# A fused layer with quantised products and routed experts: the calls on four engines put in a new order

## What was changed

The same calls are made in another order, on VectorE, ScalarE, GpSimd and TensorE. The calls of fill stand at other places and have other counts; one of them waits for the first batch's row scales to have been moved. At the end of TensorE's list last_out_high and last_out_low change places; last_add on VectorE stays as it was, with the low part added first. No function is altered. The diff is whole, with its indentation taken out; its parts belong, in order, to GpSimd (two), ScalarE (two), VectorE (three) and TensorE (three).

```diff
@@ -434,20 +434,20 @@
 root1(2)
 rstd1(3)
 shift1(3)
+gate_w(0)
 norm1(3)
-gate_w(0)
+round1(0, 0)
+gate_w(1)
+gate_w(2)
 round1(0, 1)
-gate_w(1)
-round1(0, 0)
+round1(1, 0)
 root1(3)
-round1(1, 0)
-more_consts()
-gate_w(2)
+gate_w(3)
 round1(1, 1)
+round1(2, 0)
+row_part(0)
 round1(2, 1)
-round1(2, 0)
 act_product(0)
-gate_w(3)
 round1(3, 1)
 root2(0)
 round1(3, 0)
@@ -455,21 +455,21 @@
 act_product(2)
 root2(1)
 root2(2)
-row_part(0)
-row_part(1)
+more_consts()
 act_product(3)
 round2(0)
 root2(3)
+scales_out(0)
 round2(1)
-scales_out(0)
-scales_out(1)
+row_part(1)
 row_part(2)
 row_part(3)
+scales_out(1)
 scales_out(2)
 round2(2)
-scales_out(3)
 round2(3)
 rstd2(0)
+scales_out(3)
 norm2(0, 0)
 norm2(0, 1)
 rstd2(1)
@@ -626,26 +626,26 @@
 
 norm1(1)
 norm1(2)
+scale1(0, 0)
 scale1(0, 1)
-scale1(0, 0)
+scale1(1, 1)
 scale1(1, 0)
-scale1(1, 1)
 scale1(2, 1)
-quantise1(0, 1)
 scale1(2, 0)
 quantise1(0, 0)
+quantise1(0, 1)
 quantise1(1, 0)
 quantise1(1, 1)
 move_row1(0)
+quantise1(2, 0)
 move1(0)
 scale1(3, 1)
+quantise1(2, 1)
 scale1(3, 0)
-quantise1(2, 1)
-quantise1(2, 0)
+silu(0)
+move1(1)
+quantise1(3, 1)
 move_row1(1)
-silu(0)
-quantise1(3, 1)
-move1(1)
 move1(2)
 quantise1(3, 0)
 move_row1(2)
@@ -653,37 +653,37 @@
 silu(2)
 scale2(0)
 move1(3)
+tanh_gates()
 move_row1(3)
 scale2(1)
 silu(3)
 quantise2(0)
 scale2(2)
-tanh_gates()
 quantise2(1)
 scale2(3)
 move2(0)
+quantise2(2)
 move2(1)
-quantise2(2)
 quantise2(3)
 square2(0)
 move2(2)
 square2(1)
 move2(3)
-split_high(0, 0)
 square2(2)
 square2(3)
 gelu_table()
+split_high(0, 0)
+split_high(0, 1)
 first_turned()
-split_high(0, 1)
+split_high(1, 0)
+split_high(1, 1)
 gelu(0, 0)
 hidden_high(0, 0)
 gelu(0, 1)
 hidden_high(0, 1)
+half_logits()
 turned(1)
-half_logits()
-split_high(1, 0)
 turned(2)
-split_high(1, 1)
 gelu(1, 0)
 hidden_high(1, 0)
 gelu(1, 1)
@@ -1068,65 +1068,65 @@
 aggr(0)
 var(0)
 bn(1)
+norm1(0)
 aggr(1)
+amax_w(0)
 var(1)
-norm1(0)
-amax_w(0)
 bn(2)
 guard_w(0)
 aggr(2)
-amax_x(0)
+mean_eps(0)
 recip_w(0)
 var(2)
+amax_w(1)
+amax_x(0)
+guard_w(1)
 floor_w(0)
 product_w(0)
-amax_w(1)
+recip_w(1)
 ratio1(0)
-guard_w(1)
 amax_w(2)
-recip_w(1)
 amax_x(1)
 floor_w(1)
+product_w(1)
 guard_w(2)
-product_w(1)
+ratio1(1)
 recip_w(2)
-ratio1(1)
-bn(3)
 amax_x(2)
 floor_w(2)
+centre_w()
 product_w(2)
+bn(3)
 ratio1(2)
 aggr(3)
-centre_w()
+amax2(0, 0)
+var(3)
+amax_w(3)
+guard2(0, 0)
 amax2(0, 1)
-var(3)
-amax2(0, 0)
+recip2(0, 0)
 guard2(0, 1)
-guard2(0, 0)
+amax2(1, 0)
 recip2(0, 1)
-mean_eps(2)
-amax2(1, 0)
-recip2(0, 0)
-amax_w(3)
+amax2(1, 1)
 guard2(1, 0)
+guard2(1, 1)
 guard_w(3)
-amax2(1, 1)
 recip2(1, 0)
+recip2(1, 1)
 recip_w(3)
-guard2(1, 1)
+amax2(2, 0)
 amax_x(3)
-recip2(1, 1)
+guard2(2, 0)
+mean_eps(3)
+floor_w(3)
 product_w(3)
-floor_w(3)
+recip2(2, 0)
 ratio1(3)
 amax2(2, 1)
-mean_eps(1)
-damax()
-amax2(2, 0)
 guard2(2, 1)
 recip2(2, 1)
-guard2(2, 0)
-recip2(2, 0)
+damax()
 dguard()
 gate_up(0, 0)
 drecip()
@@ -1134,12 +1134,12 @@
 guard2(3, 1)
 recip2(3, 1)
 gate_up(0, 1)
+dfloor()
 amax2(3, 0)
 guard2(3, 0)
-dfloor()
-mean_eps(0)
+amax3(0)
+mean_eps(1)
 recip2(3, 0)
-amax3(0)
 ratio2(0)
 gate_up(1, 0)
 gate_up(1, 1)
@@ -1156,75 +1156,75 @@
 gate_up(3, 1)
 amax4(1)
 guard4(1)
+amax3(3)
 recip4(1)
-amax3(3)
 ratio2(3)
 amax4(2)
 guard4(2)
 recip4(2)
 amax4(3)
-mean_eps(3)
 guard4(3)
 recip4(3)
 add_x(0)
+lmax_(0)
 add_x(1)
-lmax_(0)
+prio_(0)
 lmax_(1)
-prio_(0)
+pmax_(0)
+mean_eps(2)
+onehot_(0)
 prio_(1)
-pmax_(0)
+token(0)
 pmax_(1)
-onehot_(0)
+loc_(0)
+hot0_(0)
+hotc_(0)
 onehot_(1)
-token(0)
-token(1)
-loc_(0)
-hotc_(0)
-loc_(1)
-hot0_(0)
+add_x(2)
 hot0_(1)
-add_x(2)
 lmax_(2)
 add_x(3)
 prio_(2)
 lmax_(3)
+token(1)
 pmax_(2)
 prio_(3)
 onehot_(2)
+loc_(1)
 pmax_(3)
+norm2(2, 1)
 onehot_(3)
-norm2(2, 1)
 hot0_(2)
+token(2)
+norm2(3, 1)
 hot0_(3)
-norm2(3, 1)
+token(3)
 loc_(3)
 loc_(2)
-token(2)
-token(3)
 hotc_(1)
 hotc_(2)
 hotc_(3)
 first_turned()
 gather_index()
+relative_logits()
+split_low(0, 1, 0, 2)
 scatter_index()
+ovr()
 split_low(0, 0)
-ovr()
-split_low(0, 1, 0, 2)
 hidden_low(0, 0)
 split_low(0, 1, 2, 2)
 slot_scales()
+expert_in(1)
 hidden_low(0, 1)
-expert_in(1)
-relative_logits()
+split_low(1, 0)
 expert_in(2)
 softmax()
+hidden_low(1, 0)
 expert_in(3)
-hidden_low(1, 0)
-split_low(1, 0)
+slot_gates_out()
+expert_add(0)
+hidden_low(1, 1)
 split_low(1, 1)
-slot_gates_out()
-hidden_low(1, 1)
-expert_add(0)
 for e in range(2, E):
     if e > 2:
         expert_add(e - 2)
@@ -1467,59 +1467,60 @@
 fill(3, 0, 6)
 fill(3, 0, 8)
 turn_x(0)
+fill(3, 0, 8)
 turn_x(1)
-mean_w()
-fill(3, 0, 3)
 fill(3, 0, 2)
 turn_x(2)
+mean_w()
+fill(3, 0, 2)
+turn2(0, 0)
 turn2(0, 1)
-turn2(0, 0)
+turn2(1, 1)
 turn2(1, 0)
-fill(3, 0, 2)
 fill(3, 0, 4)
-turn2(1, 1)
+turn2(2, 0)
+turn_x(3)
 turn2(2, 1)
-turn_x(3)
 rows1(0)
 turn3(0)
-turn2(2, 0)
 rows1(1)
 product1(0)
 turn2(3, 1)
+turn3(1)
 turn2(3, 0)
-rows1(2)
-turn3(1)
 turn3(2)
 product1(1)
+rows1(2)
 product1(2)
 rows1(3)
 turn3(3)
+pe.wait_ge(row1_moved, 1)
+fill(0, 1, 2)
 turn4(0)
 product1(3)
 fill(0, 1, 3)
 turn4(1)
 fill(1, 1, 6)
+turn4(2)
 turn5(0)
-fill(2, 1, 3)
-turn4(2)
+fill(2, 1, 2)
+turn4(3)
 turn5(1)
-turn4(3)
 product2(0)
 product2(1)
 turn5(2)
-fill(3, 1, 1)
 turn5(3)
 positions(0)
+product2(2)
 positions(1)
-product2(2)
 product2(3)
 sort(0)
 sort(1)
-index(0)
 positions(2)
 positions(3)
 sort(2)
 sort(3)
+index(0)
 index(1)
 index(2)
 index(3)
@@ -1527,21 +1528,21 @@
 hidden(0, 1)
 scales()
 expert_out(0, 0)
+slots_turn(1)
 expert_out(0, 1, 0, 1)
 expert_out(0, 1, 1, 1)
-slots_turn(1)
-expert_out(0, 1, 2, 1)
-expert_out(0, 1, 3, 1)
 hidden(1, 0)
 slots_turn(2)
 hidden(1, 1)
 slot_gates()
 hidden(2, 0)
+slots_turn(3)
+expert_out(0, 1, 2, 1)
 hidden(2, 1)
-slots_turn(3)
+expert_out(0, 1, 3, 1)
+hidden(3, 0)
 expert_out(1, 0)
 expert_out(1, 1)
-hidden(3, 0)
 for e in range(3, E):
     if e > 3:
         hidden(e, 0)
@@ -1550,8 +1551,8 @@
     hidden(e, 1)
     expert_out(e - 1, 0)
     expert_out(e - 1, 1)
+last_out_high()
 last_out_low()
-last_out_high()
 
 
 _INS = ['x', 'ctx_gu', 'ctx_d', 'g_xattn', 'g_ffn', 'w_gate', 'w1', 'w2']
```

## The program it belongs to

```
def _smooth_quant_linear(x, w):
    s = sqrt(max(amax|x| over rows, EPS) / max(amax|w| over rows, EPS))
    xs, ws = x / s, w * s
    x_scale, w_scale = amax|xs| per row / 127, amax|ws| per row / 127
    return (round(xs / x_scale) @ round(ws / w_scale).T) * x_scale * w_scale.T

# xattn, for each of 4 batches: x [256, 256], gate_up [256, 256], down [256, 128]
h = _smooth_quant_linear(layernorm(x), gate_up)
gate, up = split(h, 2)
x = x + tanh(g_xattn) * _smooth_quant_linear(silu(gate) * up, down)

# ffn: 1024 rows, 8 experts of at most 128 rows, D = 256, F = 1024
n = layernorm(x)
p = softmax(n @ w_gate); e = argmax(p); place = rank of the row among those of its expert
out = x + tanh(g_ffn) * p[e] * (gelu(n @ w1[e]) @ w2[e])    # last term for place < 128 only
```

## Where the time went without the edit

| | before |
|---|---|
| time, median of 3 (lowest, highest) | 108.41 us (108.39, 108.86) |
| span of the profiled execution | 106.5 us |
| TensorE products, busy | 95.1 us (89%) |
| VectorE, busy | 83.8 us (79%) |
| ScalarE, busy | 71.8 us (67%) |
| GpSimd, busy | 58.8 us (55%) |
| chain that ended last | PE 53%, DVE 30%, issue 4%, POOL 4%, DMA 4% |

### One profiled run, no edit

One profiled execution on the slowest core, in us unless ns is written; L12 is line 12 of the kernel. 1 busy time (PEld: TensorE's weight loads), 2 busy tenths in 40 slices (PEclk: granted clock), 3 DMA queues, 4 the chain that ended last, 5 costly groups with the idle time before them and its releaser, 6 DMA issues.

```text
span 106.5 us, 2202 instructions
## 1 busy us (share of the span) xinstructions
PE 95.1 (89%) x738; PEld 81.2 (76%) x738; DVE 83.8 (79%) x244; ACT 71.8 (67%) x158; POOL 58.8 (55%) x102
## 2 busy tenths in 40 slices
PE   0996699998799999999999999999999999999940
PEld 0344358977656977889879998999989999898930
DVE  1499999999892999999668499999959669397510
ACT  5003999999899899935635919997839658395000
POOL 6163679899988589968777302361705206051141
PEclk9999999999999999999999999999999999999997
DMA  0899399889991962410387999999999601001011
GB/s 26 255 323 317 119 380 355 295 243 307 375 346 26 298 200 96 167 33 6 98 292 292 289 358 371 350 368 358 362 409 344 240 5 45 5 0 49 6 49 49
DMA packets 14602, 22.66 MB, mean 213 GB/s; under 512 B 1287, under 2 KB 13063, under 8 KB 13568
## 3 DMA queue, kind: packets, MB, share of 16 engines
q1 hardware_dynamic: 13824, 20.46, 56.3%
q0 software_dynamic: 768, 2.07, 5.5%
HBM read 20.46 MB, written 2.10 MB: 212 GB/s over the span
## 4 chain that ended last, share of the span: by engine, by line
PE 53%; DVE 30%; issue 4%; POOL 4%; DMA 4%; POOLq 1%; SPq 1%; DVEq 0%
PE bk L1428 27%; PE bk L1439 13%; PE bk L1441 6%; DVE am L805 4%; DMA x<-in_x 4%; DVE x L886 3%; DVE am L752 2%; DVE am L758 2%; PE bk L1375 2%; DVE st L729 2%; DVE wide_a L826 2%; PE bk L1412 2%; POOL wide_a L376 1%; POOLq L38 1%; DVE prio L901 1%
## 5 line engine op out<-in xcount | busy, mean ns | idle before, releaser
L498 POOL DMA_INDIRECT out<-xrow,sidx x8 | 13.7, 1713 | 30.5 <-DVE xrow L1052 29.1
L1428 PE MATMUL bk<-rows_w,w_sb 128*128 128x128 f32 x192 | 23.1, 276 | 0.1
L1428 PEld LDWEIGHTS bk<-rows_w,w_sb 128*128 128x128 f32 x192 | 22.2, 192 | 0.4 <-DVE rows_w L992 0.2
L1439 PE MATMUL bk<-w2p,hh 128*128 128x512 f32 x56 | 20.9, 411 | 0.3
L1441 PE MATMUL bk<-w2p,hl 128*128 128x256 f32 x56 | 15.7, 281 | 0.0
L590 ACT ACTIVATE w2p<-w_sb 128x1024 fp32r<-128x1024 f32 x12 | 12.2, 1053 | 5.0 <-PE bk L1441 5.0
L1040 DVE TENSOR_TENSOR hl<-bk,hh 128x512 fp32r<-128x512 f32 x16 | 10.8, 687 | 5.4 <-ACT hh L611 5.4
L1031 DVE TENSOR_TENSOR w2p<-w_sb,w2p 128x1024 fp32r<-128x1024 f32 (+1 forms) x13 | 14.4, 1137 | 0.3
L1247 PE MATMUL bk<-identb,upper 128*128 128x512 bf16 x38 | 11.0, 429 | 2.7 <-POOL upper L311 2.7
L1439 PEld LDWEIGHTS bk<-w2p,hh 128*128 128x128 f32 x56 | 10.6, 189 | 2.8 <-issue 0.6
L604 ACT ACTIVATE bk<-bk 128x512 f32<-128x512 f32 x16 | 9.4, 585 | 3.6 <-PE bk L1428 3.6
(11 more groups left out here) (177 smaller groups left out, 225.3 us busy)
## 6 DMA issues: line engine op xcount, KB each, us to landing
w_sb<-in_w SPq DMA_DIRECT2D x12, 1024.0 KB, 6.8
x<-in_x SPq DMA_DIRECT2D x4, 256.0 KB, 4.1
cw<-in_ctx_gu SPq DMA_DIRECT2D x4, 256.0 KB, 4.9
cw<-in_w SPq DMA_DIRECT2D x1, 1024.0 KB, 5.5
out<-x SPq DMA_DIRECT2D x4, 256.0 KB, 2.5
x<-in_w SPq DMA_DIRECT2D x1, 1024.0 KB, 5.2
wide_a<-in_w SPq DMA_DIRECT2D x1, 1024.0 KB, 5.0
wide_b<-in_w SPq DMA_DIRECT2D x1, 1024.0 KB, 8.5
```

The source lines that it names most:

```text
L498: nc.gpsimd.indirect_dma_start(out_rows, bass.IndirectOffsetOnAxis(ap=sidx[:, e:e + 1], axis=0), yo[:, e % 2, :], None, bounds_check=last_ ...
L1428: ins = nc.tensor.matmul(HB[e % 2][:, m, n * C:(n + 1) * C], wv[:, k, f:f + P], xgT[:, e % B, k], start=(k == 0), stop=(k == K - 1))
L1439: nc.tensor.matmul(YB[e % 2], hh[:, e % 2, n], w2p[:, e % 2, n].rearrange("p a d -> p (a d)"), start=(n == 0), stop=False)
```

## Measured

Run time went up by 1.3%.

The changed kernel took 110.1 us (109.44 to 110.36) where the kernel before took 108.4 us beside it. The ratio of the runs, which is not that of the two medians (1.016), is 1.0133 of before, with a 95% interval of 1.0089 to 1.0177. Slower, and outside the predicted range. The profiled execution has a span of 108.3 us instead of 106.5.

What follows compares the result with a forecast made beforehand. VectorE was taken to bound about 5 to 45 us, TensorE from 48 us to the last product, then a VectorE add and a scatter. Gains of 1.1 to 1.2 us less 0.5 netted 0.7: 107.7 us, range 106.5 to 108.9.

Steps and rivals of the forecast that it cites:

- way to the other side: var(1) behind norm1(0), amax_w(0): second statistics 1.2 us later; VectorE waiting 0.5 us, no middle gain: 109.4 us; slower: 0.23.
- No operation disappears but a little filling: Whole kernel: operations stay but for a little filling, so only waits ahead of 48 us can be recovered or made.
- The third amax4: VectorE's 1.85 us idle: turn4(2) starts 1.4 us sooner, but add_x(0) also waits for ScalarE; moved tanh gives 0.2 us.
- The alternating short operations between add_x(0) and the sort: VectorE, 40.3 to 45.4 us: add_x(2) loses hot0_(1), loc_(1) and token(1) ahead of it; 0.6 us gained.
- The first expert's waits: First expert's products: slots_turn(1) fills a wait of 0.43 us; 0.3 us taken as gain.
- The end: Kernel's end: last_out_high first puts both adds of 0.48 us behind the last product; 0.5 us lost.

## Looking back

### Why the prediction was wrong

The main cause of the measured outcome is the new order of the calls ahead of 27 us, on all four engines. With this new front alone the kernel before took 109.91 us instead of 108.54, 1.0125 of it; the whole change was at 1.0133 and 1.0147. The prediction's sum has no term for this stretch; only its way to the other side looked there.

**"No operation disappears but a little filling, so the change can only recover waits ahead of 48 us, or make new ones."** This step failed: the same operations became longer. VectorE has no wait over 0.3 us in this stretch behind the first loads, before or after the change, and yet it came to ratio2(0), the call that ends its part of this stretch at about 25 us, 0.57 to 1.16 us later, counted from the third batch's statistics. Two things did it.

The first is no wait on a semaphore: the same instructions took longer. This is VectorE (guards, of two or four elements a partition) beside GpSimd (rounding) in the changed kernel's timeline:

```profile
17.33 0.66 DVE L813 TENSOR_SCALAR q1s<-am 128x2 f32<-128x2 f32 x2
...
22.25 0.42 DVE L838 TENSOR_SCALAR amd<-amd 128x4 f32<-128x4 f32 x1
...
25.66 0.54 DVE L813 TENSOR_SCALAR q1s<-am 128x2 f32<-128x2 f32 x1
```

```profile
17.35 0.62 POOL L369 TENSOR_SCALAR ints<-wide_b 128x512 bf16<-128x512 f32 x1 [0.28 <-ACT wide_b L535]
...
21.45 1.20 POOL L369 TENSOR_SCALAR ints<-wide_b 128x512 bf16<-128x512 f32 x2
...
25.55 0.62 POOL L369 TENSOR_SCALAR ints<-wide_b 128x512 bf16<-128x512 f32 x1
```

The first row holds two guards, of 0.15 and 0.55 us. These held ones end within 0.03 us of the end of the GpSimd instruction beside them; the others there take 0.15 to 0.20 us. In the kernel before none of the nine takes more than 0.27 us:

```profile
21.27 0.16 DVE L813 TENSOR_SCALAR q1s<-am 128x2 f32<-128x2 f32 x1
...
21.86 0.15 DVE L838 TENSOR_SCALAR amd<-amd 128x4 f32<-128x4 f32 x1
...
23.09 0.17 DVE L813 TENSOR_SCALAR q1s<-am 128x2 f32<-128x2 f32 x1
```

In the new order the rounding falls on the guards, in the old one mostly on long reductions, which it doesn't lengthen (0.68 us each in both). In a profile of the changed kernel with no fall of the clock, eight L813 took 244 ns each and L838 418, against 186 and 149 before, while four L765 took 154 instead of 188: 0.46 + 0.27 - 0.14 = 0.59 us more on a saturated engine, where ratio2(0) was 0.57 us later from the third batch on. The Trainium skill, "SBUF — State Buffer", section "Who interferes with whom", says that a tensor_scalar of VectorE can, when its operands meet the conditions of a two-port mode, contend with GpSimd for a pair of ports that they share, and that the one that issues second "fully blocks". The trace agrees, by the ends just given. No run took these holds away, so their share is read from the trace, not tried.

The second is TensorE's clock. After a stretch of 1 us in which it was busy only 0.61 us, it fell from 2.4 to 1.2 GHz for about 3 us, and turns of tiles that VectorE's maxima need took 1.00 to 1.06 us instead of 0.61 to 0.66. One guard more was held behind them: the last guard row of the changed kernel above, 0.54 us, is 0.20 without the fall. This happened in some executions: with the new front and no constant products added, 12 of 24 had a mean clock below 0.985; of the executions of the kernel before none did. The profiles without the fall have the same stretch, busy 0.61 us, so that stretch alone does not bring it. With the new front alone the executions with the fall took 110.03 us on average and those without 109.31, so it costs 0.7 us when it comes. Three constant products in the gaps held the clock in all 14 executions of the two kernels that had them. The Trainium skill, "TensorE: Matmul & The Clock Gate", section "Part 1: The HAM clock gate", says that the clock is held down by default, that activity releases it, and that its two states are half and full; the trace agrees in that it shows levels of 0.50 and 1.00. With the three products, which held the clock, the changed kernel was still at 1.0109 of before and, with the old end too, at 1.0132, and the new front alone without the fall was at 109.31 us, 0.77 above the kernel before. So the order itself, by these executions and by the 0.57 us of the traces, costs about what the fall costs.

**The third amax4: its wait of 1.85 us would shrink and give about 0.2 us by way of the tanh.** The wait shrank to 0.33, but nothing came of it: from ratio2(0) to add_x(0) it took 11.86 us instead of 11.57. The prediction had said that add_x(0) hangs on ScalarE too, and in the new order it does, by a longer chain. ScalarE waits 0.22 us for recip4(1), which now stands behind amax3(3); behind ScalarE's last scaling TensorE does turn4(3), and turn5(1) now stands between that and product2(0), for which add_x(0) waits 0.62 us. With the new order of this stretch alone the kernel took 109.01 us where the old one took 108.54.

**The alternating short operations between add_x(0) and the sort: 0.6 us gained.** Nothing: 10.73 us after and 10.65 before, from add_x(0) to the copy that starts the experts. The estimate took operations that were moved behind add_x(2) as time saved, though VectorE does them ahead of that copy all the same.

**The first expert's waits: 0.3 us gained.** The number came out in the first profile (54.44 us instead of 54.74 for the experts), in part by luck: the 0.43 us that it was priced from are idle time of the weight loads, while the products themselves waited 0.13 us there, and all their waits in the experts came to 0.39 us before and 0.21 after. In other profiles it was wrong: the second gathered block of rows landed late, softmax stands behind it, and TensorE waited 0.46 to 0.60 us for softmax (55.18 to 55.22 us for the experts). Alone, the new order of the experts with the new end took 109.14 us where the kernel before took 108.54.

**The end: 0.5 us lost.** Right: from the last product to the last scatter 1.32 us instead of 0.86.

**The other side: var(1) behind norm1(0) and amax_w(0), 109.4 us.** The side was right and the stretch too, the mechanism hardly: norm1(0) waits 0.27 us for GpSimd's root, but the third batch's statistics start at 7.77 us after the change and 7.70 before, so almost nothing of that wait is left there. That the side came true is in part luck.

What stays open: the three stretches alone cost 1.25%, 0.49% and 0.52%, more together than the whole. A part of that is one loss counted twice, since the stretch from ratio2(0) to the copy that starts the experts is 0.33 us longer with the new front alone, too, and not much more with both (0.37). And the two kernels with the old front, 1.0040 with the new end and 1.0107 with the old one, don't agree; of the second, the one profile shows a load 0.62 us late, though the list of the loads is the same in every kernel. How much the rest costs beside the front is known only as between 0.4% and 1.1%.

### What to carry to other kernels

On an engine without gaps a new order can lose though no wait appears: compare the duration of the same instruction in both traces, and see what the other engines do beside it. When constant products are moved, look for stretches where TensorE is left short of work, and look at more than one execution, since the clock may fall only in some. When two partial sums change places at the end, look which adds then stand behind the last product: putting the sums back took 0.45 us off the end here. That moving the adds instead would do as well is not shown.

### What was not expected of the hardware

- A VectorE instruction on two or four elements a partition can last until the GpSimd instruction beside it ends: 0.36 to 0.55 us, where the others of its kind took 0.15 to 0.20 in the same profile.
- The same program has executions with a fall of TensorE's clock and without it on the same chip, 0.7 us apart.
- GpSimd's instruction for a gather took 1.86 to 2.27 us beside a subtraction of VectorE on 1,024 columns in SBUF, and 1.00 us with no such operation beside it. That the one causes the other is read from timelines, and no run tried it.
